# Reordering one step of a 1,024-step recurrence: layer 1's last group, layer 2's first group and VectorE's sums and rests

## The diff under test

TensorE, layer 1: hidden groups 0 to 2 take memory half 1, then groups 0 to 2 take half 2, and then group 3 takes both halves. Before, all four groups took half 1 and then all four half 2. Layer 2: hidden group 0 is multiplied for both output halves first, then groups 1 to 3 for output half 1, then groups 1 to 3 for output half 2. Before, all groups went into output half 1 and then all into half 2. The first transpose of a step moves from between the layers to the end, behind the second `fill`.

VectorE: the second rest of hidden group 0 goes ahead of the sum of group 3, the second rest of group 2 ahead of the first rest of group 3. The sum of the second output half goes ahead of the first rest of memory half 1, and the second difference ahead of that half's second rest.

```diff
--- before.py
+++ after.py
@@ -518,23 +518,23 @@
                     take_sum(1)
                     take_sum(2)
                     hid_rest(0, 0)
+                    hid_rest(0, 1)
                     take_sum(3)
-                    hid_rest(0, 1)
                     hid_rest(1, 0)
                     hid_rest(2, 0)
                     hid_rest(1, 1)
+                    hid_rest(2, 1)
                     hid_rest(3, 0)
-                    hid_rest(2, 1)
                     dve.wait_ge(hist_done, now)
                     hid_rest(3, 1)
                     between()
                     sum_products(dve, 0, now)
                     difference(dve, 0, now)
                     update(dve, 0, twice)
+                    sum_products(dve, 1, now)
                     first_rest(dve, 0, now)
-                    sum_products(dve, 1, now)
+                    difference(dve, 1, now)
                     second_rest(dve, 0, now)
-                    difference(dve, 1, now)
                     update(dve, 1, twice)
                     first_rest(dve, 1, now)
                     second_rest(dve, 1, now)
@@ -612,6 +612,20 @@
                     if k == KD - 1:
                         last.then_inc(rows_ps_ready, 1)
 
+                def first_layer(g, h):
+
+                    for m in range(GT * g, GT * g + GT):
+                        for k in (2 * h, 2 * h + 1):
+                            last = product(y_bank, m, GT, w1m, mem_hi, k, k == 0)
+                    return last
+
+                def second_layer(g, h):
+
+                    for m in (2 * h, 2 * h + 1):
+                        for k in range(GT * g, GT * g + GT):
+                            last = product(p_bank, m, 2, w2t, hid_hi, k, k == 0)
+                    return last
+
                 def step(pair, a, t):
                     done = pair * (2 * CH) + (a * CH + t)
                     now = pe.snap(done + 1)
@@ -626,28 +640,28 @@
                                 turn_rows(pair * 2 + a, e, 2 * (t - at) + piece)
 
                     pe.wait_ge(mem_ready[0], twice)
-                    for m in range(KH):
-                        for k in (0, 1):
-                            product(y_bank, m, GT, w1m, mem_hi, k, k == 0)
+                    for g in range(NG - 1):
+                        first_layer(g, 0)
                     pe.wait_ge(mem_ready[1], twice)
-                    for m in range(KH):
-                        for k in (2, 3):
-                            last = product(y_bank, m, GT, w1m, mem_hi, k, False)
-                        if m % GT == GT - 1:
-                            last.then_inc(y_ready[m // GT], 1)
+                    for g in range(NG - 1):
+                        first_layer(g, 1).then_inc(y_ready[g], 1)
+                    first_layer(NG - 1, 0)
+                    first_layer(NG - 1, 1).then_inc(y_ready[NG - 1], 1)
                     fill(t, 0, tok[1 - a]).then_inc(fill_begun, 1)
-                    turned(0)
-
-                    for h in range(2):
-                        for q in range(NG):
-                            if h == 0:
-                                pe.wait_ge(hid_ready[q], now)
-                            for m in range(2 * h, 2 * h + 2):
-                                for k in range(GT * q, GT * q + GT):
-                                    last = product(p_bank, m, 2, w2t, hid_hi, k, k == 0)
-                        last.then_inc(p_ready[h], 1)
+
+                    pe.wait_ge(hid_ready[0], now)
+                    second_layer(0, 0)
+                    second_layer(0, 1)
+                    for g in range(1, NG):
+                        pe.wait_ge(hid_ready[g], now)
+                        last = second_layer(g, 0)
+                    last.then_inc(p_ready[0], 1)
+                    for g in range(1, NG):
+                        last = second_layer(g, 1)
+                    last.then_inc(p_ready[1], 1)
                     pe.wait_ge(fill_done, done + (1 + START))
                     fill(t, 1, tok[1 - a])
+                    turned(0)
                     turned(1)
 
                 give_tokens(0)
```

## The program it belongs to

```python
# layer 0: one memory row per batch entry, updated token by token (8 sequences, 1024 tokens, D = 512)
h = jnp.maximum(_layernorm(x, axis=-1), 0.0)
def step(memory, token):
    h = jnp.concatenate([token, memory], axis=-1)
    h = jax.nn.gelu(h @ W1.T + b1, approximate=False)     # W1 is adj, 1024 x 1024
    proposed = h @ W2.T + b2                              # W2 is 512 x 1024
    g = jax.nn.sigmoid(proposed)
    memory = memory * (1.0 - g) + proposed * g
    return (memory, memory)
x = x + jnp.swapaxes(jax.lax.scan(step, zeros(8, 512), jnp.swapaxes(h, 0, 1))[1], 0, 1)

# layer 1, untouched by the change
h = jnp.maximum(_layernorm(x, axis=-1), 0.0)
...
x = x + jnp.einsum('bne,fe->bnf', jnp.einsum('bnm,bmd->bnd', K, v), W_O)  # K: two causal row-stochastic kernels, gated
```

## Where the time went without the edit

| what | value |
|---|---|
| time, median of 3 runs | 6601.44 us (6598.61 to 6603.17) |
| the profiled execution: its own time | 6602.74 us |
| its span | 6601.0 us |
| TensorE matmul busy | 6139.3 us (93%) |
| VectorE busy | 4856.6 us (74%) |
| ScalarE busy | 2691.4 us (41%) |
| mean granted TensorE clock, whole span | 0.689 |
| the same in 2000 to 2015 us, each 5 us | 0.50 |
| step to step in most steps at 2004 to 2010 us (first product sum to the next) | 4.73 us |

### Profiler output for the unedited kernel

How to read it: one execution, slowest core, us unless ns; L and a number is a source line. 1 busy time by engine, 2 the same in 40 slices (tenths; PEclk the granted TensorE clock), 3 DMA queues, 4 the chain that set the end, 5 groups by cost and what they waited for, 6 DMA issues and landing times. The chain is left out here.

```text
span 6601.0 us, 347077 instructions
## 1 busy us (share of the span) xinstructions
PE 6139.3 (93%) x146092; PEld 4962.6 (75%) x146092; DVE 4856.6 (74%) x26672; ACT 2691.4 (41%) x11278; POOL 231.8 (4%) x1036
## 2 busy tenths in 40 slices
PE   5999999999999999999999999999996999999999
PEld 4888888888888888888888888888884555555555
DVE  6777777777877777777778777777774765556667
ACT  1444444444444444444444444444442333333333
POOL 0000000000000000000000000000000000000000
PEclk6656565666656565655556665656566999999999
DMA  2000000000000000000000000000001110100111
GB/s 68 11 17 11 17 20 11 17 11 17 11 20 11 17 11 17 11 20 17 11 17 11 17 14 17 11 17 11 17 14 70 39 33 31 34 33 29 37 39 36
DMA packets 65446, 143.27 MB, mean 22 GB/s; under 512 B 7440, under 2 KB 7440, under 8 KB 63888
## 3 DMA queue, kind: packets, MB, share of 16 engines
q1 hardware_dynamic: 63888, 120.88, 5.9%
HBM read 87.04 MB, written 33.82 MB: 18 GB/s over the span
## 5 line engine op out<-in xcount | busy, mean ns | idle before, releaser
L565 PEld LDWEIGHTS psum<-mem,w1m_hi 128*128 128x128 f16 x32768 | 1816.3, 102 | 418.6 <-DVE mem L404 388.4
L565 PEld LDWEIGHTS psum<-hid,w2t_hi 128*128 128x128 f16 x32768 | 1827.7, 102 | 340.3 <-DVE hid L514 330.2
L565 PE MATMUL psum<-mem,w1m_hi 128*128 128x24 bf16 x32768 | 1926.3, 181 | 166.9 <-DVE mem L404 63.9
L565 PE MATMUL psum<-hid,w2t_hi 128*128 128x24 bf16 x32768 | 1966.9, 181 | 94.0 <-DVE hid L514 30.3
L565 PE MATMUL psum<-hid,w2t_lo 128*128 128x24 bf16 x32768 | 1946.3, 179 | 0.3 <-issue 0.3
L565 PE MATMUL psum<-mem,w1m_lo 128*128 128x24 bf16 x32768 | 1906.3, 179 | 0.0
L565 PEld LDWEIGHTS psum<-hid,w2t_lo 128*128 128x128 f16 x32768 | 1851.2, 103 | 0.4 <-issue 0.4
L565 PEld LDWEIGHTS psum<-mem,w1m_lo 128*128 128x128 f16 x32768 | 1830.4, 103 | 0.0
L344 ACT ACTIVATE hid<-pre_sum 128x16 f32<-128x16 f32 x4096 | 873.6, 216 | 950.4 <-DVE pre_sum L507 949.5
L507 DVE TENSOR_REDUCE pre_sum<-psum 128x16 f32<-128x64 f32 x4096 | 883.4, 223 | 412.1 <-PE psum L565 412.1
L514 DVE TENSOR_TENSOR hid<-hid 128x16 f32<-128x16 f32 x8192 | 995.8, 170 | 27.5 <-issue 8.9
(11 more groups left out here) (212 smaller groups left out, 7083.6 us busy)
## 6 DMA issues: line engine op xcount, KB each, us to landing
xa<-in_x SPq DMA_DIRECT2D x72, 256.0 KB, 4.2
rows_l<-x SPq DMA_DIRECT2D x9, 2048.0 KB, 9.8
xc<-in_x SPq DMA_DIRECT2D x68, 256.0 KB, 3.7
x<-xo SPq DMA_DIRECT2D x65, 256.0 KB, 2.9
xr<-x SPq DMA_DIRECT2D x64, 256.0 KB, 2.8
out<-o SPq DMA_DIRECT2D x64, 256.0 KB, 2.0
adj_sb<-in_adj SPq DMA_DIRECT2D x1, 4096.0 KB, 13.2
adj_m<-in_adj SPq DMA_DIRECT2D x1, 4096.0 KB, 22.2
```

The costliest lines, as they stand in the source:

```text
L565: last = nc.tensor.matmul(banks[m // per][:, at:at + W], w[i][:, k, m * P:(m + 1) * P], parts[:, k, :, :], start=first and m % per == 0 an ...
```

## Expected

The bound was the loop closing each of 1,024 serial steps, TensorE not the whole bound; -0.22 + 0.16 + 0.04 made about -0.02 to -0.04 us a step, some -30 us, so 6,570 us, range 6,490 to 6,640.

## On the chip

New time over old: 0.9869, so faster.

| what | before | after |
|---|---|---|
| time, median of 4 runs | 6600.6 us (6598.6 to 6603.2) | 6514.4 us (6511.9 to 6517.3) |
| ratio, 95% interval | | 0.9869 (0.9852 to 0.9886) |
| the profiled execution: its span | 6601.0 us | 6515.6 us |
| mean granted TensorE clock, whole span | 0.689 | 0.751 |
| mean of 1,016 steps (inside the loop body) | 4.735 us | 4.653 us |

What follows compares the result with a forecast made beforehand.

Steps and rivals of the forecast that it cites:

- First group: Layer 1's first group: complete after 24 + 8 matmuls instead of 32 + 8; gain about 0.22 us a step.
- First product sum: Layer 2's first half: complete after 40 matmuls instead of 32, loss 0.21 us, about 0.05 covered; net loss 0.16 us.
- Memory half 1: VectorE's memory update: second sum and second difference stand ahead of half 1's rests, making it some 0.04 us later.
- The way to a slower kernel: VectorE's in-order queue holds memory back by 0.05 us a step: 6,650 us; chance of slower 0.23.
- Transposes: TensorE, both now at the step's end: they fall into idle time that grows there, so no change.

## Looking back

### Why the kernel got faster by more than was forecast

The forecast had the direction and most of the mechanism, and named 6,570 us; the kernel took 6514.4, inside the range of 6,490 to 6,640. It put the gain at 30 us where 86 were measured, because one term of its sum was mis-sized, and the sum is a small difference between larger terms: 0.045 us a step decides between 30 us and most of 86.

**The main cause of the measured outcome.** A step's loop runs through layer 1's first hidden group. That group was complete after 40 matmuls; now it is complete after 32, and the memory half that it needs then is there, since VectorE updates the second half 0.662 us after the first instead of 0.896. From a step's first matmul to the first Gelu sum it is 1.085 us instead of 1.318, in steps at the same granted clock. Against that stands 0.160 us in layer 2 and almost nothing else, which leaves 0.085 us a step. Three pieces need each other: with VectorE's old order around the update put back alone the kernel took 6770.5 us, with layer 1's old order alone 6726.0, with layer 2's old order alone 6707.4, all slower than the 6600.6 of before. That the fourth piece, VectorE's new order over the hidden groups, is needed is not shown: it was not put back alone, and with layer 1's old order in place, putting it back too made the kernel faster, 6665.9 us instead of 6726.0.

**First group, forecast -0.22 us a step: right.** Measured -0.233: 8 matmuls fewer at 0.027 us, and a wait of 0.016 us for half 2 that is gone. The forecast put half 2 some 0.67 us after half 1, in time for the 25th matmul; it was 0.66, and no wait is left there at clock 0.50 (0.044 us at 1.00).

**First product sum, forecast +0.16: the size came out right, in part by luck.** Measured +0.160 (1.147 to 1.307 us after layer 2's start). The forecast put it down to 40 matmuls ahead of the sum instead of 32, less 0.05 us of waits that a longer first group covers. The matmuls alone make it 1.279, as measured with the order of the hidden groups' rests and of layer 1 put back: +0.132, since the wait for group 1's rests that the longer first group covers is 0.08 us and not 0.05. The other 0.028 us come from a second bound that the forecast did not have: the last group's second rest starts 1.646 us after the first Gelu sum instead of 1.435. With layer 2's old order, 32 matmuls, that rest keeps the sum at 1.306 all the same. Two bounds of nearly the same size meet there, so removing either one alone gains at most 0.03 us. The last rest is late for two reasons: VectorE takes the last group's sum behind a rest that waits, and in layer 1's new order that group's last matmul itself comes 0.2 us later after the first Gelu sum (0.635 us instead of 0.422).

**Memory half 1, forecast +0.04: this is the step that failed.** The forecast charged the second product sum and the second difference to half 1's rests, as they now stand ahead of them in VectorE's queue. Measured -0.005, so 0.045 us a step, 46 us of the 56 by which the forecast missed. A rest depends on the scan or on the rest before it: the first starts about 0.3 us after the scan, the second 0.21 us after the first; an independent instruction occupies VectorE for only 0.10 to 0.14 us, and fits between. With nothing between the two rests the second starts 0.507 us after the scan, with the difference there 0.517, with the second sum there, which was the old order, 0.524; and with the difference moved out from between them alone, the next step's first matmul comes only 0.002 us sooner. The old order already paid for what the forecast added anew. The remaining 10 us are two effects: the first group and the way from the Gelu sum to layer 2 gained 0.013 and 0.008 us more than forecast, 21 us, and the forecast had already taken 10 of them by putting -0.03 us for terms that add up to -0.02.

**The way to a slower kernel, VectorE's queue holding memory back: not here, but close.** The second sum is free only while its matmuls are done in time. With layer 2's old order the sum had to wait and started 0.16 us later (0.339 us after the scan instead of 0.175), it stood in half 1's way, and the next step began 0.934 us after the scan instead of 0.742. Layer 2's new order, which costs nothing next to the late last rest, is what keeps the way clear. The other part of it, what VectorE works in front of the first product sum in some steps (layer norm pieces and others), costs some 15 us: the mean over all steps of the way from layer 2's start to that sum is 0.027 us above the median of the steps at clock 0.50, and was 0.012 before. The clock, below, gives about as much back.

**Transposes, forecast no change: right, since they were moved.** The idle time between the layers (0.585 us from layer 1's last matmul to layer 2's first, of which the token part's three matmuls fill about 0.3) shrank to 0.364, and the one at the end grew from 0.626 to 0.835. With the first transpose put back between the layers the kernel took 6539.7 us, 25 us more.

**The granted clock explains little.** It rose from 0.598 to 0.681 over the recurrence, mean of the steps. Steps at 1.00 are 0.10 us shorter than steps at 0.50 before and 0.078 after, so a rise by 0.083 is worth 0.013 us a step by these two levels, 13 us; by a straight line through all steps after, 6 us. Among steps at 0.50 alone the step still lost 0.085 us. In the five variants whose step was longer than 4.8 us the mean was 0.57 to 0.60. Which of the two moves the other was not tried by itself.

### What to carry to other kernels

In a serial loop, follow the one way that closes it and add start-to-start times of rows with the same clock; the engine with 93% busy time was not the bound here, and after the change it waits longer for the memory and the step is shorter. Whoever delays a dependent instruction by putting others ahead of it should first see how long it waits for its own input: up to that, the others were nearly free here (0.01 us), and past it what sticks out was paid: a sum that started 0.16 us later made the step's end 0.19 us later. A reordering whose parts feed one another has to be tried whole, since here each of three parts taken back alone made the kernel slower than it had been. And a part that was never taken back alone may be one that costs: VectorE's new order over the hidden groups did so in the one setting in which it was tried.

### What the runs showed of the hardware

Small matmuls hardly gain from the clock. A pair of a 128x128 f16 weight load and a 24-column matmul starts every 27 ns in steps at clock 0.50 (1.2 GHz) and every 25 ns at 1.00 (2.4 GHz), while its weight load is recorded with 102 ns and its matmul with 180. The Trainium skill, in "TensorE: Matmul & The Clock Gate", section "Wait — 56ns, not 53.3ns?", states that start-to-start never drops below about 25 ns, however small the matmul; these traces agree with 25 ns.

VectorE starts an independent instruction long before the one ahead ends: in one update of the changed kernel the second half's product sum starts at 2006.83 and is recorded with 0.20 us, the first half's first rest behind it starts at 2006.95, the difference at 2007.06, the next rest at 2007.17. A dependent one waits: 0.22 us between two rests, 0.26 from a product sum to its difference, 0.29 from the scan to the rest.
